# The first chunk's attention: its list of items in another order

**Profile.** How to read it: one execution, slowest core, us unless ns; L and a number is a source line. 1 busy time by engine, 2 the same in 40 slices (tenths; PEclk the granted TensorE clock), 3 DMA queues, 4 the chain that set the end, 5 groups by cost and what they waited for, 6 DMA issues and landing times.

```text
span 1527.5 us, 48271 instructions
## 1 busy us (share of the span) xinstructions
PE 1493.6 (98%) x20568; PEld 1366.5 (89%) x20568; DVE 1152.3 (75%) x2289; ACT 775.8 (51%) x1684; POOL 165.3 (11%) x273
## 2 busy tenths in 40 slices
PE   6799999999999999999999999999999999999999
PEld 4487898989989999998999999899998989999897
DVE  5779699878777777867777687777878778787653
ACT  3352463646546464664646556364654636465431
POOL 2202002020100201011020100102010010101000
PEclk9999999999999999999999999999999999999999
DMA  8443253332434434243432425233243443324100
GB/s 262 111 104 64 49 99 64 81 81 51 104 61 101 71 72 83 53 102 71 104 68 60 106 50 101 62 95 70 52 107 61 98 68 78 78 53 102 30 29 15
DMA packets 283062, 121.09 MB, mean 79 GB/s; under 512 B 249696, under 2 KB 265056, under 8 KB 282848
## 3 DMA queue, kind: packets, MB, share of 16 engines
q1 hardware_dynamic: 280784, 117.48, 36.0%
q10 hardware_dynamic: 2064, 0.53, 0.2%
HBM read 37.76 MB, written 16.78 MB: 36 GB/s over the span
## 4 chain that ended last, share of the span: by engine, by line
PE 88%; DVE 7%; DMA 2%; issue 1%; ACT 1%; POOL 0%; DVEq 0%; SPq 0%; ACTq 0%; POOLq 0%
PE bank L1489 23%; PE bank L1490 23%; PE bank L1515 11%; PE bank L1455 7%; PE bank L1456 7%; PE bank L1355 2%; PE bank L1357 2%; PE bank L1356 2%; PE bank L1371 2%; PE bank L1372 2%; PE bank L1373 2%; PE bank L1400 2%; PE bank L1364 1%; PE bank L1428 1%; PE bank L1426 1%
## 5 line engine op out<-in xcount | busy, mean ns | idle before, releaser
L1489 PE MATMUL bank<-H,W 128*128 128x128 f16 x6720 | 777.7, 219 | 1.5 <-DVE H L1009 1.2
L1490 PE MATMUL bank<-H,W 128*128 128x128 f16 x6720 | 777.7, 219 | 0.0
L1489 PEld LDWEIGHTS bank<-H,W 128*128 128x128 fp8e5 x6720 | 656.5, 98 | 5.3 <-DVE H L1009 1.5
L1490 PEld LDWEIGHTS bank<-H,W 128*128 128x128 fp8e5 x6720 | 657.4, 98 | 2.9
L1455 PE MATMUL bank<-hT,W 128*128 128x256 f16 x1024 | 228.6, 273 | 1.9 <-DVE hT L906 1.9
L1456 PE MATMUL bank<-hT,W 128*128 128x256 f16 x1024 | 228.6, 273 | 0.0
L1014 DVE TENSOR_TENSOR C<-bank,C 128x256 f32<-128x256 f32 x240 | 101.1, 421 | 144.5 <-PE bank L1490 120.8
L1515 PE MATMUL bank<-W,h 128*128 128x256 fp8e5 x1624 | 208.0, 273 | 1.7 <-DVE h L1044 1.2
L1515 PEld LDWEIGHTS bank<-W,h 128*128 128x128 f16 x1624 | 154.5, 98 | 21.8 <-issue 1.3
L619 POOL TENSOR_TENSOR xn<-pvs 128x128 f32<-128x128 f32 x120 | 60.3, 503 | 1047.7 <-DVE pvs L981 1047.7
L672 ACT ACTIVATE Pf<-bank,nmax 128x128 f32<-128x128 f32 x496 | 140.7, 368 | 35.1 <-DVE nmax L968 26.8
(11 more groups left out here) (150 smaller groups left out, 2040.6 us busy)
## 6 DMA issues: line engine op xcount, KB each, us to landing
Qst<-q_bounce SPq DMA_DIRECT2D x120, 128.0 KB, 2.7
Y<-in_x_dram SPq DMA_DIRECT2D x16, 512.0 KB, 3.7
R<-X SPq DMA_DIRECT2D x16, 512.0 KB, 3.1
q_bounce<-Qhl SPq DMA_DIRECT2D x120, 64.0 KB
out_dram<-R SPq DMA_DIRECT2D x15, 512.0 KB, 4.2
W<-in_L_ffn_k_dram SPq DMA_DIRECT2D x10, 512.0 KB, 7.5
W<-in_L_ffn_k_dram SPq DMA_DIRECT2D x2, 1024.0 KB, 18.7
PT<-Phl SPq DMA_TRANSPOSE x120, 3.1
```

The source lines that it names most:

```text
L1489: mm(o, w, H0[:, 0, i, b_of, :], start=first, stop=False, skip_group_check=True)
L1490: last = mm(o, w, H0[:, 1, i, b_of, :], start=False, stop=i == PAIRS - 1, skip_group_check=True)
```

**Old kernel.**

| what | value |
|---|---|
| time, median of 3 runs (lowest, highest) | 1530.05 us (1529.55, 1530.85) |
| the profiled execution: time, span | 1529.32 us, 1527.5 us |
| PE busy, PEld busy | 1493.6 us (98%), 1366.5 us (89%) |
| DVE, ACT, POOL busy | 1152.3 us (75%), 775.8 us (51%), 165.3 us (11%) |
| PE busy in the first two of 40 slices (38.2 us each) | 0.6 and 0.7, then 0.9 or more |
| first feed-forward matmul (L1455) starts | 74.92 us |

**Task.**

```python
x = x + tanh(g_xattn[0]) * xattn(layernorm(x), ctx, ctx, Wq, Wk, Wv, Wo, bq, bk, bv, bo)  # 16 heads of 32
x = x + tanh(g_ffn[0]) * ffn(layernorm(x), k0, k1, k2, s0, s1, s2)
# xattn: Q, K, V; softmax(Q K^T / sqrt(32)) V; out @ Wo + bo, in float32
# ffn: h = concat([h, -h]); three products with sign matrices (+1 or -1 from booleans), ReLU * 2 between
# x (2, 2048, 512), ctx (2, 128, 512), sign matrices 1024x2048, 2048x2048, 2048x512
```

**Change tried.** The list of the first chunk is no longer made by loops but written out, with the same items in another order. WEAVE_0 has three small moves; a table WEAVE_1 for the chunk after it has the entries of WEAVE. The weight steps of chunks 0 and 1 are written as tables, `last_weights` becomes a step of `weight_step` in its place, and one part moves by a slot.

```diff
-        12: [(1, ("Q", 2)), (1, ("QS", 2)), (1, ("QL", 1)), (1, ("Q", 3))],
-        13: [(1, ("QD", 3))],
+        12: [(1, ("QS", 2)), (1, ("QL", 1))],
+        13: [(1, ("Q", 2)), (1, ("Q", 3)), (1, ("QD", 3))],
...
-        28: [(1, ("EX", 6))],
-        29: [(1, ("PS", 6)), (1, ("PV", 4)), (1, ("S", 7))],
+        28: [(1, ("EX", 6)), (1, ("S", 7))],
+        29: [(1, ("PS", 6)), (1, ("PV", 4))],
...
-        33: [(1, ("PV", 6))],
-        34: [(1, ("CT", 0))],
+        34: [(1, ("PV", 6)), (1, ("CT", 0))],
...
+    WEAVE_1 = {
...
-    FIRST = first(("LN", 0), ("LN", 1), ("N1", 0), ("N1", 1), ("T1", 0), ("T1", 1), ("CQ", 0), ("CQ", 1), ("CQ", 2),
-                  ("CQ", 3), ("CX", 0), ("CX", 1), ("SCALARS", 0), ("Q", 0), ("Q", 1), ("QP", 0), ("QD", 0),
-                  ("K", 0), ("KP", 0), ("QP", 1), ("KM", 0), ("K", 1), ("KP", 1), ("KM", 1), ("QD", 1), ("S", 0))
-    EARLY = {1: first(("KP", 2), ("KM", 2)), 2: first(("QP", 2), ("VP", 0)), 3: first(("KP", 3), ("KM", 3)),
-             4: first(("QP", 3)), 5: first(("KP", 4)), 6: first(("KP", 5)), 7: first(("KP", 6)), 8: first(("KP", 7))}
-    MIDDLE = {0: first(("V", 0), ("K", 2)), 1: first(("V", 1), ("Q", 2)), 2: first(("QD", 2), ("K", 3)),
-              3: first(("Q", 3), ("BO", 0)), 4: first(("QD", 3), ("XB", 0), ("K", 4), ("CO", 0)),
-              5: first(("XB", 1), ("K", 5), ("CL", 0), ("CO", 1)), 6: first(("K", 6), ("CL", 1), ("CO", 2)),
-              7: first(("K", 7), ("CL", 2), ("CO", 3)), 8: first(("CL", 3)), 9: first(("W0", 0))}
-    for k in range(U + 2):
-        FIRST += EARLY.get(k, [])
-        FIRST += first(*((kind, k + ahead) for kind, ahead in (("S", 1), ("EX", 0)) if 0 <= k + ahead < U))
-        FIRST += first(("PV", k - 2)) if k > 2 else []
-        FIRST += MIDDLE.get(k, [])
-        FIRST += first(("PT", k - 1)) if 0 <= k - 1 < U else []
-        FIRST += first(("PV", 0)) if k == 2 else []
-        FIRST += first(("CT", k - 8)) if k >= 8 else []
-    FIRST += [(1, ("LN", 0)), (1, ("LN", 1))]
-    FIRST += first(("WO", 0), ("WO", 1), ("N2", 0), ("N2", 1), ("V", 2), ("V", 3), ("T2", 0), ("T2", 1))
+    FIRST = [(0, ("LN", 0)), (0, ("LN", 1)), (0, ("N1", 0)), (0, ("N1", 1)), (0, ("T1", 0)), (0, ("T1", 1)),
+             (0, ("CQ", 0)), (0, ("CX", 0)), (0, ("CQ", 1)), (0, ("CQ", 2)), (0, ("CQ", 3)), (0, ("CX", 1)),
+             (0, ("SCALARS", 0)), (0, ("QP", 0)), (0, ("KP", 0)), (0, ("Q", 0)), (0, ("QD", 0)), (0, ("K", 0)),
+             (0, ("KM", 0)), (0, ("QP", 1)), (0, ("K", 1)), (0, ("KP", 1)), (0, ("KM", 1)), (0, ("QD", 1)),
+             (0, ("Q", 1)), (0, ("S", 0)), (0, ("S", 1)), (0, ("EX", 0)), (0, ("V", 0)), (0, ("K", 2)),
+             (0, ("KP", 2)), (0, ("KM", 2)), (0, ("S", 2)), (0, ("EX", 1)), (0, ("V", 1)), (0, ("PT", 0)),
+             (0, ("QP", 2)), (0, ("VP", 0)), (0, ("Q", 2)), (0, ("S", 3)), (0, ("EX", 2)), (0, ("QD", 2)),
+             (0, ("K", 3)), (0, ("PT", 1)), (0, ("PV", 0)), (0, ("KP", 3)), (0, ("KM", 3)), (0, ("S", 4)),
+             (0, ("EX", 3)), (0, ("PV", 1)), (0, ("BO", 0)), (0, ("PT", 2)), (0, ("Q", 3)), (0, ("QP", 3)),
+             (0, ("S", 5)), (0, ("EX", 4)), (0, ("PV", 2)), (0, ("QD", 3)), (0, ("XB", 0)), (0, ("CO", 0)),
+             (0, ("PT", 3)), (0, ("KP", 4)), (0, ("K", 4)), (0, ("S", 6)), (0, ("EX", 5)), (0, ("PV", 3)),
+             (0, ("XB", 1)), (0, ("K", 5)), (0, ("CL", 0)), (0, ("CO", 1)), (0, ("PT", 4)), (0, ("CO", 2)),
+             (0, ("KP", 5)), (0, ("S", 7)), (0, ("EX", 6)), (0, ("K", 6)), (0, ("CL", 1)), (0, ("PV", 4)),
+             (0, ("PT", 5)), (0, ("KP", 6)), (0, ("EX", 7)), (0, ("K", 7)), (0, ("PV", 5)), (0, ("PT", 6)),
+             (0, ("CL", 2)), (0, ("CO", 3)), (0, ("PV", 6)), (0, ("CL", 3)), (0, ("PT", 7)), (0, ("CT", 0)),
+             (0, ("PV", 7)), (0, ("W0", 0)), (0, ("CT", 1)), (0, ("KP", 7)), (1, ("LN", 0)), (0, ("WO", 0)),
+             (0, ("WO", 1)), (0, ("N2", 0)), (1, ("LN", 1)), (0, ("N2", 1)), (0, ("V", 2)), (0, ("V", 3)),
+             (0, ("T2", 0)), (0, ("T2", 1))]
...
-                                     ((30, 31, 32, 33), 3, 3, range(4)), ((35, 36, 38, 40), 3, 4, range(4)),
+        31: [(3, 3, 0), (3, 3, 1)],
+        32: [(3, 3, 2)],
+        33: [(3, 3, 3)],
```

More of the change, by code:

```diff
@@ L148, in gated_block_kernel @@
         48: [(2, ("T1", 1))],
+    }
+    WEAVE_1 = {
[41 rows of a table added]
     }
@@ L192, in gated_block_kernel, with order_of @@
     }
-    ORDER_0, ORDER = ([item for slot in sorted(where) for ahead, item in where[slot] if ahead == 1]
-                      for where in (WEAVE_0, WEAVE))
+    ORDERS = [[item for slot in sorted(where) for ahead, item in where[slot] if ahead == 1]
+              for where in (WEAVE_0, WEAVE_1, WEAVE)]
+    def order_of(a):
+        return ORDERS[min(a - 1, 2)]
     def woven(s, f):
@@ L201, in there @@
             return f + ahead < CHUNKS and (item[0] != "LOAD" or f + 2 < CHUNKS)
-        return [(ahead, item) for ahead, item in (WEAVE if f else WEAVE_0).get(s, []) if there(ahead, item)]
-    def first(*items):
-        return [(0, (kind, n)) for kind, n in items]
-    FIRST = first(("LN", 0), ("LN", 1), ("N1", 0), ("N1", 1), ("T1", 0), ("T1", 1), ("CQ", 0), ("CQ", 1), ("CQ", 2),
-                  ("CQ", 3), ("CX", 0), ("CX", 1), ("SCALARS", 0), ("Q", 0), ("Q", 1), ("QP", 0), ("QD", 0),
-                  ("K", 0), ("KP", 0), ("QP", 1), ("KM", 0), ("K", 1), ("KP", 1), ("KM", 1), ("QD", 1), ("S", 0))
@@ L231, in gated_block_kernel @@
-    FIRST_ITEMS = [item for a, item in FIRST if a == 0]
[L234 to L241, removed]
-                                     ((30, 31, 32, 33), 3, 3, range(4)), ((35, 36, 38, 40), 3, 4, range(4)),
[L243 to L246, removed]
+        return [(ahead, item) for ahead, item in (WEAVE_0, WEAVE_1, WEAVE)[min(f, 2)].get(s, []) if there(ahead, item)]
@@ new lines, in gated_block_kernel @@
+    FIRST = [(0, ("LN", 0)), (0, ("LN", 1)), (0, ("N1", 0)), (0, ("N1", 1)), (0, ("T1", 0)), (0, ("T1", 1)),
[17 rows of a table added]
+    FIRST_ITEMS = [item for a, item in FIRST if a == 0]
+    FIRST_FFN = {
+        0: [("W0", 1)],
+        1: [("W0", 2)],
+        3: [("W0", 3)],
+        7: [("VP", 1)],
+    }
+    LATE_WEIGHTS = {
+        9: [(0, 0)],
+        16: [(1, 0)],
+        18: [(0, 1)],
+        19: [(4, 0)],
+        20: [(0, 2)],
+        22: [(2, 0)],
+        24: [(0, 3)],
+        25: [(1, 1)],
+        26: [(0, 4)],
+        28: [(1, 2)],
+        30: [(3, 0)],
+        33: [(1, 3)],
+        35: [(1, 4)],
+        37: [(2, 1)],
+        39: [(2, 2)],
+        41: [(2, 3)],
+        44: [(3, 1)],
+    }
@@ new lines, in gated_block_kernel @@
+    PARTS = {
+        14: [(2, 4, 0)],
+        15: [(2, 4, 1)],
+        16: [(2, 4, 2)],
+        17: [(2, 4, 3)],
+        18: [(4, 1, 0)],
+        19: [(4, 1, 1)],
+        20: [(4, 2, 0)],
+        21: [(4, 2, 1)],
+        22: [(4, 3, 0)],
+        23: [(4, 3, 1)],
+        24: [(3, 2, 0)],
+        25: [(3, 2, 1)],
+        26: [(3, 2, 2)],
+        27: [(3, 2, 3)],
+        28: [(4, 4, 0)],
+        29: [(4, 4, 1)],
+        31: [(3, 3, 0), (3, 3, 1)],
+        32: [(3, 3, 2)],
+        33: [(3, 3, 3)],
+        35: [(3, 4, 0)],
+        36: [(3, 4, 1)],
+        38: [(3, 4, 2)],
+        40: [(3, 4, 3)],
+        43: [(4, 1, 2)],
+        44: [(4, 1, 3)],
+        45: [(4, 2, 2)],
+        46: [(4, 2, 3)],
+        47: [(4, 3, 2)],
+        48: [(4, 3, 3)],
+        49: [(4, 4, 2), (4, 4, 3)],
+    }
@@ L248, in gated_block_kernel @@
     ON_PE = ("Q", "S", "PV", "WO")
-    LOOP_BANK = {item: 5 + n % 3 for n, item in enumerate(i for i in ORDER if i[0] in ON_PE)}
+    LOOP_BANK = {item: 5 + n % 3 for n, item in enumerate(i for i in ORDERS[-1] if i[0] in ON_PE)}
     KIND_BANKS = {"V": (4, 4), "S": (0, 1), "PT": (2, 3), "PV": (4, 5), "T1": (2, 3), "CT": (2, 3), "WO": (0, 1)}
@@ L857, in _ @@
                     feed(slot, f)
-                    if f == 0 and s in FIRST_FFN:
-                        prepare(FIRST_FFN[s])
+                    for item in FIRST_FFN.get(s, []) if f == 0 else []:
+                        prepare(item)
                     for ahead, item in woven(s, f):
@@ L1205, in weight_step @@
                 ahead = (step - 1) * 4 if not third else 8 * (parts[0] // 2) + 2 * (step - 1)
-                if step == 0:
+                if third and step == 0:
+                    dve.wait_ge(k2_in, 32)
+                    dve.wait_ge(masks_made, 2)
+                    w2 = words(W2[:, 0:4].rearrange("p b i n -> p (b i n)"))
+                    V_.tensor_scalar(w2, w2, 7, ones_mask[:, :], ALU.logical_shift_left, ALU.bitwise_xor)\
+                        .then_inc(w2_made, 1)
+                elif step == 0:
                     dve.wait_ge(k1_in[q], 32)
@@ L1229, in weight_step @@
                     V_.tensor_tensor(S4, L12, S2, ALU.subtract, saturate=False).then_inc(made, through)
[L1231 to L1236, removed]
             V_.memset(own_head[:, :], 0.0).then_inc(head_zero, 1)
```

(10 more changed lines are left out.)

**Forecast.** Before the feed-forward matmuls, the prediction took waits in the queues between attention's links, not TensorE, as the limit. Savings of 1.6, 1.3 and 1.0 us sum to 3.9, the rest cancelling: 1526.1 us, within 1522.5 and 1529.5.

**Effect.** New time over old: 0.9967, so close to no change.

| what | before | after |
|---|---|---|
| time, median (lowest, highest) of six runs | 1530.38 us (1528.05, 1530.92) | 1525.20 us (1523.78, 1525.94) |
| the profiled execution: time, span | 1529.32 us, 1527.5 us | 1525.94 us, 1524.2 us |
| first feed-forward matmul | 74.92 us | 71.28 us |
| span behind it | 1452.6 us | 1452.9 us |

The ratio is 0.9967, with a 95% interval of 0.9954 to 0.998: faster by 3.1 to 7.0 us. In the two profiled executions the first feed-forward matmul starts 3.6 us earlier, and what follows has kept its length.

The account below looks back on a forecast made before the run.

Parts of the forecast that it names:

- A start that comes earlier arrives at the end whole: From the feed-forward matmuls on: TensorE is full, so time saved in the first 75 us should reach the end whole.
- Q 1 stood ahead of the first keys for 1.6 us: First chunk, TensorE's queue: with Q 1 no longer ahead, keys, their mask and the first score come 1.6 us earlier.
- Q 2 stood ahead of the first turn for 1.3 us: First chunk, TensorE's queue: the first turn no longer stands behind Q 2, worth 1.3 us.
- Two weight copies of 0.52 us each stand in the chain and are paid in full: First chunk, between exponent and turn: two weight copies of 0.52 us each move behind the turn, worth 1.0 us.
- the three pieces were taken for all: First 75 us: three pieces leave the attention's chain, for Q 1, Q 2 and two weight copies; sum 3.9 us.
- The rest cancels; the tables for later chunks are worth a few tenths at most: VectorE's last stretch and next chunk's work: two moves cancel; later moves in a full stretch, a few tenths either way.
- The clock as the way to slower: Output projection and last value products: gaps keep TensorE's clock low, giving 1533 us; high clock, 1523; slower overall 0.06.

**Why the prediction was right, and where a step of it missed.**

The main cause of the gain is where five side products and copies stand in the in-order queues of the first 75 us: two query products (Q 1, Q 2), a key product (K 4) and two copies of output weights (CO 2, CO 3) no longer stand between two links of the attention's chain. A link that they held up is the turn: a unit's probabilities go through TensorE and are copied by ScalarE and VectorE (PT 0 to PT 7, the first to the eighth). With the list alone changed the kernel took 1525.06 us against 1529.53 (ratio 0.997, 0.996 to 0.9981); with the tables alone, 1529.61 (1.0004, 0.9995 to 1.0013); with the new list but those five items in their old places, 1530.07 against 1529.35 (1.0004, 0.9995 to 1.0013). The forecast was 1526.1 us, 3.9 us faster; measured were 1525.20 us and 5.2 us, with an interval of 3.1 to 7.0. The measured figures of the table are distances between two marks in one profiled execution with the item put back, against the same distance in the changed kernel.

| place | forecast | measured by putting it back |
|---|---|---|
| Q 1 behind the first keys instead of ahead | 1.6 us | 1.68 us |
| Q 2 behind the first turn instead of ahead | 1.3 us | 1.30 us |
| two copies of the output weights behind a turn | 1.0 us | 0.76 us |
| K 4 behind the fourth turn | none | 0.82 us |
| sum | 3.9 us | 4.56 us |

- *A start that comes earlier arrives at the end whole.* Right. In the eight profiled executions the first feed-forward matmul starts between 71.28 and 75.71 us, and the span behind it is 1452.5 to 1453.1 us in all of them.
- *Q 1 stood ahead of the first keys for 1.6 us.* The place was right: put back alone it moved VectorE's copy of the second turn from 33.89 to 35.57 us, 1.68 us. That the size fits is partly luck. It was read from an execution in which Q 1 became fast halfway (1.67 us); in the kernel with it put back Q 1 took 2.56 us at the slow pace, and 0.8 of them did not come through, as keys that come first run slowly instead: 2.05 us from the first key product to VectorE's step on it, against 1.24. The profiles of before and after showed a lead of only 0.66 us there (19.59 against 20.25), since TensorE changed pace at different moments in them; with the list of before a second execution had its first key product at 20.04 us instead of 19.08.
- *Q 2 stood ahead of the first turn for 1.3 us.* Right: 9.50 us from the first score to VectorE's copy of the turn with Q 2 put back, 8.20 without; the four profiled executions with Q 2 ahead of the turn agree within 0.01 us, and so do the four with it behind. At the second turn 1.22 of the 1.30 are left (13.03 us from the first score against 11.81).
- *Two weight copies of 0.52 us each stand in the chain and are paid in full.* The place was right and the size too large: 0.76 us instead of 1.04. One returned 0.23 us, the other 0.53. In the kernel after, VectorE came to its copy of the sixth turn straight from other work, so at that turn no more was to be had from ScalarE. That each piece is paid in full came near to holding only for Q 2.
- *The step that missed: the three pieces were taken for all.* The fifth key product, K 4, 0.97 us on TensorE, stood between a weighting and the fourth turn, and the chain of the kernel before shows it as a link of its own (42.10 us, key product; 43.07, turn; 43.55, ScalarE's copy). The new list puts it behind the turn, and with it put back 0.82 us returned. The edit was in the diff and the link in the chain; the forecast did not put the two side by side for that item. So its sum was too small although one of its three terms was too large: the three measured 3.74 us against 3.9, and K 4 came on top.
- *The rest cancels; the tables for later chunks are worth a few tenths at most.* Nothing showed: with the tables alone changed, and with the five items back in the new list, the ratio to the kernel before is 1.0004. The interval of both, 0.8 us faster to 2.0 us slower, is too wide to tell a few tenths from nothing. One more move can matter: the old list has the fourth query product (Q 3) ahead of the third turn, the new one behind it. In the profile of before Q 3 was fast and cost nothing; in the profile of the old list with the new tables it ran at the slow pace, and the third turn came 0.43 us later behind the second. No gain of that shows in the median: the kernel with the five items back keeps Q 3 behind the turn, and took 1530.07 us.
- *The clock as the way to slower.* It did not come, but the clock did move. The window of 50 to 60 us went from a granted 0.96 to 0.56 and that of 60 to 70 from 0.70 to 0.93, so that 7 or 8 of the output projection's 24 matmuls ran at the slow pace instead of 11 or 12. The fall came with the gaps ahead of the projection (TensorE busy for 0.89 of the 4 us from 48 to 52 in the kernel after, for 1.35 of the 4 us from 56 to 60 in the one before) and the rise inside it, both earlier. In the other six profiles the slow ones were between 4 and 12, with no trend that follows the list; with one profile of each kernel this looks like spread between executions, and is not shown to be a gain of the change.
- *What the clock is worth in the kernel before.* Of 33 further timed executions of it, 30 had a recorded mean granted clock of 0.995 to 0.998 and took 1528.23 to 1531.07 us; three had 1.000 and took 1524.73, 1526.12 and 1526.66. The 14 with the new list (the whole change, or the list alone) all had 0.996 or 0.997 and took 1523.76 to 1525.94. So the gain of the new list does not come with a higher recorded clock, and the old list with the clock up comes near it. No trace of the three is kept, so where they saved their time stays open.

The five places sum to 4.56 us and the medians differ by 5.2; the interval of 3.1 to 7.0 holds both. The parts add up: with 1.22 us for Q 2 they are 4.48 us, and with all five items back VectorE's copy of the seventh turn starts at 55.58 us, 4.44 us later than in the changed kernel (51.14). At the first feed-forward matmul 3.72 of these are left (75.00, 71.28): in that execution 4 or 5 matmuls of the output projection were slow instead of 7 or 8, and a slow one takes 0.43 us instead of 0.22. So a gain ahead of the projection reaches its end changed by the clock of that execution; whether the clock adds something of its own to the 4.56 on the median was not settled.

**What to carry to other kernels.**

In a stretch where short work passes between engines in order, read the chain of waits for pieces that nothing in the chain asked for, and price each by its length on the chain at most: here such pieces (three products of 0.97, 1.31 and 2.56 us and two copies of together 1.04) returned two thirds to all of it when moved behind the link they delayed; the rest stayed where the next engine had no idle time left, or where the piece that moved up ran at the slower clock. Go through a reordered list item by item against the chain, as an unnamed piece is easily passed over. And before two single profiles are subtracted, look whether TensorE had the same pace in both; distances between two marks of one stretch are safer than absolute times.

**What the runs showed of the hardware.**

TensorE's pace at the start differs between executions of one list. With the first chunk's list of before, 15 of its first 24 query matmuls were 0.21 us apart and the rest 0.11 in one execution (granted clock 0.50, the 1.2 GHz level, in 16 to 18 us and 0.96 in 18 to 20), and all 24 were 0.21 us apart in another, of the kernel that differs only in the later tables. The Trainium skill, "TensorE: Matmul & The Clock Gate", Part 1 (The HAM clock gate), says that the number of slow matmuls at a kernel's start varies from run to run of the same kernel; these traces, of two kernels with the same first list, agree, with 15 and 24.

The granted clock was 1.00 in the window of 16 to 18 us of the execution after, although its matmuls stood 0.21 us apart there, the pace that goes with 0.50 in the execution before. This is the windows view of the kernel before and then of the kernel after, TensorE alone:

```profile
16.00:18.00 2.00, 2.00 (x11) 0.50 1.04 404
```

```profile
16.00:18.00 2.00, 2.00 (x12) 1.00 0.99 381
```

So near the start the distance between matmuls is the better witness of the two. The same page of the Trainium skill, "TensorE: Matmul & The Clock Gate", in "Seeing it yourself", says that the clock's events in a trace have been seen to be unreliable on this chip; the 1.00 at a pace of 0.21 us agrees.
